# Two cross attentions: the norm of the rows of batches 1 to 7 moves from ScalarE to GpSimd

### What is the reference?

```
h   = (x[b] - mean(x[b])) * rsqrt(var(x[b]) + 1e-5)      # over the 256 columns: the norm
q   = h @ Wq (+ bq)
k,v = ctx[b] @ Wk (+ bk), ctx[b] @ Wv (+ bv)             # 64 rows of context, 16 heads
p   = softmax(q k^T / sqrt(head))
x[b] = x[b] + (p v) @ Wo (+ bo)                          # in x1 times a gate of the batch
```

### Which lines change?

In both cross attentions the step `apply` leaves the program of ScalarE and is put into that of GpSimd, at the same place of the list. The first batch's `xn` is made before the section, so only batches 1 to 7 are affected. The formula becomes `(x + neg_mean) * rstd`, so `neg_mean` is now only the mean times -1, and one small GpSimd instruction for each batch goes away. In x0 the bias addition stays behind it in the same step.

```diff
@@ x0, GpSimd (x1 is the same but without the bias lines) @@
                                 link(nc.gpsimd.tensor_tensor(out=rstd[:], in0=var_eps[:], in1=half_neg[:], op=ALU.pow))
-                                link(nc.gpsimd.tensor_tensor(out=neg_mean[:], in0=mv[:, :, 0], in1=rstd[:], op=ALU.mult))
-                                nc.gpsimd.tensor_scalar(neg_mean[:], neg_mean[:], -1.0, 1.0, ALU.mult, ALU.mult)\
+                                nc.gpsimd.tensor_scalar(neg_mean[:], mv[:, :, 0], -1.0, 1.0, ALU.mult, ALU.mult)\
                                     .then_inc(C["rstd_ready"], 1)
                             elif kind == "apply":
                                 b = arg[0]
+                                if b == 0:
+                                    pool.sem_inc(C["xn_ready"], QT)
+                                else:
+                                    pool.wait_ge(C["rstd_ready"], b + 1)
+                                    pool.wait_ge(C["rows_ready"], b)
+                                for t in range(QT if b else 0):
+                                    nc.gpsimd.tensor_scalar(xn[:, t, :], x_tile(b, t), neg_mean[:, t:t + 1], rstd[:, t:t + 1],
+                                                            ALU.add, ALU.mult).then_inc(C["xn_ready"], 1)
                                 if n == 1:
                                     pool.wait_ge(C["bias_in"], 1)
                                 pool.wait_ge(C["xn_ready"], n * QT)
@@ x0 and x1, ScalarE @@
-                            elif kind == "apply":
-                                b = arg[0]
-                                act.wait_ge(C["rstd_ready"], n)
-                                if b == 0:
-                                    act.sem_inc(C["xn_ready"], QT)
-                                else:
-                                    act.wait_ge(C["rows_ready"], b)
-                                for t in range(QT if b else 0):
-                                    nc.scalar.activation(xn[:, t, :], x_tile(b, t), ACT.Identity, bias=neg_mean[:, t:t + 1],
-                                                         scale=rstd[:, t:t + 1]).then_inc(C["xn_ready"], 1)
```

More of the change, by code:

```diff
@@ L1580, in _ @@
                                 link(nc.gpsimd.tensor_tensor(out=rstd[:], in0=var_eps[:], in1=half_neg[:], op=ALU.pow))
-                                link(nc.gpsimd.tensor_tensor(out=neg_mean[:], in0=mv[:, :, 0], in1=rstd[:], op=ALU.mult))
-                                nc.gpsimd.tensor_scalar(neg_mean[:], neg_mean[:], -1.0, 1.0, ALU.mult, ALU.mult)\
+                                nc.gpsimd.tensor_scalar(neg_mean[:], mv[:, :, 0], -1.0, 1.0, ALU.mult, ALU.mult)\
                                     .then_inc(C["rstd_ready"], 1)
+                            elif kind == "apply":
+                                b = arg[0]
+                                if b == 0:
+                                    pool.sem_inc(C["xn_ready"], QT)
+                                else:
+                                    pool.wait_ge(C["rstd_ready"], b + 1)
+                                    pool.wait_ge(C["rows_ready"], b)
+                                for t in range(QT if b else 0):
+                                    nc.gpsimd.tensor_scalar(xn[:, t, :], x_tile(b, t), neg_mean[:, t:t + 1], rstd[:, t:t + 1],
+                                                            ALU.add, ALU.mult).then_inc(C["xn_ready"], 1)
                             elif kind == "quant":
@@ L1716, in _ @@
                                     exp_of(waiting.pop())
[L1717 to L1726, removed]
                             elif kind == "context":
```

### Where does the old version spend its time?

One profiled execution on the slowest core, in us unless ns is written; L12 is line 12 of the kernel. 1 busy time (PEld: TensorE's weight loads), 2 busy tenths in 40 slices (PEclk: granted clock), 3 DMA queues, 4 the chain that ended last, 5 costly groups with the idle time before them and its releaser, 6 DMA issues. The chain is left out here.

```text
span 3040.8 us, 39486 instructions
## 1 busy us (share of the span) xinstructions
PE 2791.8 (92%) x15410; PEld 1637.0 (54%) x15410; DVE 1567.6 (52%) x2597; ACT 1101.4 (36%) x1448; POOL 619.3 (20%) x787
## 2 busy tenths in 40 slices
PE   6999997986899998799989999899999899999999
PEld 3445443553233322366668888545555467776555
DVE  4667775884788888433111111267776444453322
ACT  2444444541555655312112222134444343331110
POOL 1334334431123221100400000212110122220000
PEclk8899999998999999899999999989999899999999
DMA  6325222101011111210135555435233100000000
GB/s 89 48 36 71 30 29 71 47 1 44 29 52 52 38 36 36 87 56 14 55 120 181 182 183 182 84 42 64 43 51 43 60 2 23 11 1 7 14 14 21
DMA packets 152814, 171.04 MB, mean 56 GB/s; under 512 B 25916, under 2 KB 139324, under 8 KB 152636
## 3 DMA queue, kind: packets, MB, share of 16 engines
q1 hardware_dynamic: 147672, 154.28, 22.1%
q0 software_dynamic: 4992, 14.69, 1.5%
HBM read 88.42 MB, written 25.17 MB: 37 GB/s over the span
## 5 line engine op out<-in xcount | busy, mean ns | idle before, releaser
L963 DVE TENSOR_REDUCE a1Mx<-ps 128x2 f32<-128x1024 f32 x256 | 306.4, 1211 | 49.1 <-PE ps L756 44.6
L843 ACT ACTIVATE a1Pt<-ps 128x1024 f32<-128x1024 f32 x256 | 256.6, 1022 | 162.8 <-PE ps L734 162.6
L963 DVE TENSOR_REDUCE a0Mx<-ps 128x4 f32<-128x512 f32 (+2 forms) x192 | 197.3, 1039 | 84.6 <-PE ps L716 83.3
L963 DVE TENSOR_REDUCE a2Mx<-ps 128x4 f32<-128x512 f32 (+2 forms) x192 | 197.2, 1040 | 72.3 <-PE ps L716 72.2
L843 ACT ACTIVATE a0Pt<-ps 128x1024 f32<-128x1024 f32 (+1 forms) x192 | 164.0, 879 | 109.7 <-PE ps L739 108.2
L843 ACT ACTIVATE a2Pt<-ps 128x1024 f32<-128x1024 f32 (+1 forms) x192 | 164.1, 880 | 105.4 <-PE ps L716 105.4
L2358 ACT ACTIVATE e_hT<-ps,e_b 128x256 f32<-128x256 f32 x192 | 80.5, 470 | 300.7 <-PE ps L2322 300.7
L2331 PE MATMUL ps<-e_w,e_hT 128*128 128x256 f32 x768 | 172.2, 382 | 12.2 <-ACT e_hT L2358 12.2
L716 PE MATMUL ps<-mask_q,identb 128*128 128x128 bf16 (+2 forms) x704 | 176.8, 251 | 0.0
L2322 PE MATMUL ps<-e_xsT,e_w 128*128 128x256 f32 x768 | 171.4, 382 | 2.4 <-DMA e_w<-L_ffn_W 2.4
L2331 PEld LDWEIGHTS ps<-e_w,e_hT 128*128 128x128 f32 x768 | 143.9, 190 | 36.7 <-ACT e_hT L2358 18.1
(11 more groups left out here) (325 smaller groups left out, 5091.2 us busy)
## 6 DMA issues: line engine op xcount, KB each, us to landing
e_w<-L_ffn_W SPq DMA_DIRECT2D x48, 1024.0 KB, 7.4
a0Q<-a0parts SPq DMA_DIRECT2D x64, 128.0 KB, 4.2
a0K<-a0parts SPq DMA_DIRECT2D x64, 128.0 KB, 5.8
a1Q<-a1parts SPq DMA_DIRECT2D x128, 64.0 KB, 2.6
a1K<-a1parts SPq DMA_DIRECT2D x128, 64.0 KB, 2.6
a2Q<-a2parts SPq DMA_DIRECT2D x64, 128.0 KB, 4.2
a2K<-a2parts SPq DMA_DIRECT2D x64, 128.0 KB, 5.5
sorted_rows<-x0zeros SPq DMA_DIRECT2D x8, 768.0 KB, 4.0
```

The costliest lines, as they stand in the source:

```text
L843: nc.scalar.activation(to[:, hs[0]:hs[-1] + 1, 0:w], unit_view(bank, len(hs), w), ACT.Exp, scale=1.0 / math.sqrt(HD)).then_inc(A["exp_done ...
L963: nc.vector.reduce_max(cols, unit_view(bank, len(hs), w), AX.X).then_inc(A["max_done"], 1)
```

### How fast was the old version?

| | |
|---|---|
| time, median of 3 runs | 3041.82 us (3031.96 to 3045.12) |
| profiled execution, its own time | 3042.4 us |
| span of the profile | 3040.8 us |
| TensorE (PE) busy | 2791.8 us, 92% |
| VectorE (DVE) busy | 1567.6 us, 52% |
| ScalarE (ACT) busy | 1101.4 us, 36% |
| GpSimd (POOL) busy | 619.3 us, 20% |
| granted TensorE clock, mean of the run | 0.967 |
| x0 and x1 in the span | about 478 to 680 us and 2424 to 2720 us |

### What did the forecast say?

The prediction took TensorE's in-order queue to bound both cross attentions. It summed 3041.8 + 22 (x0's late transposes) - 1 (x1's opening) = 3063 us and predicted 3062 us, range 3053 to 3068 us.

### Faster or slower?

Run time went up by 1.1%.

The changed kernel took 3076.66 us (median, 3060.42 to 3080.67) beside 3043.47 us for the kernel before. The ratio is 1.0114 with a 95% interval of 1.0075 to 1.0153, about 35 us slower (the two medians lie 33 us apart). The forecast was slower, 3062 us, with a range that ended at 3068 us: the direction held, the size did not.

The account below looks back on a forecast made before the run.

Parts of the forecast that it names:

- Main cause: x0: GpSimd reaches the norm only behind tile 2's product, ending about 541.7 us; transposes wanted at 538.04 start 3.7 us late.
- 6 x 3.7 = +22 us: x0, batches 2 to 7: each transpose starts 3.7 us late and shifts everything behind it in TensorE's queue, +22 us.
- almost nothing catches up: x0: everything behind the late transpose shifts, and the next product depends on scores from that queue, so no time returns.
- The strongest counter-case: x0: TensorE's small waits for ScalarE and VectorE vanish, absorbing most lateness; about 3048 us; chance of within 0.5% 0.16.
- freeing ScalarE brings little: Both loops: ScalarE loses 2.06 us per batch, but TensorE does not wait for it there, so little comes back.
- x1's loop costs nothing: x1's loop: the norm would end at 2556.5 us, before the transpose at 2561.61 us, so no cost.
- x1's opening: Opening of x1: ScalarE's norm no longer stands ahead of copies TensorE waits for (0.81 us); about -1 us once.

### Why was the prediction right in direction and too small in size?

The changed kernel is about 35 us slower because GpSimd finishes the norm of x0 some 3.6 us after TensorE wants it, in six batches, and because TensorE then works for a few microseconds behind each of these gaps at half its clock. In x0's loop that is 21.4 us of waiting and 13.8 us of slower matmuls.

- **Main cause, right.** In x0 GpSimd reaches the norm only behind its product of tile 2 of the batch, so xn comes after TensorE wants it. The forecast said that the transposes would start 3.7 us late in each of six batches, 22 us in all. Measured: six new waits of 3.8 to 4.2 us, and 21.4 us more idle time of TensorE in the loop of x0. When GpSimd did the same norm ahead of that product, the kernel took 3037.44 us beside 3038.28 us before the change, and the loop of x0 162.7 us beside 162.5 us. So the place in the queue is the cause, not the engine.
- **Wrong: the price of a late start.** The forecast shifted everything behind the gap and took the later work at the durations of before. The step that failed is "6 x 3.7 = +22 us" as the whole cost. TensorE had run x0's loop at a granted clock of 1.00; after each gap there was a stretch at 0.50. In four of the six the transposes and the output matmuls took 1.97 and 5.6 to 5.7 us instead of 1.07 and 3.69 us; the first two lost less. That is 13.8 us more busy time for the same matmuls, which makes 35.2 us with the waiting. With the gap filled by 16 small matmuls whose output is thrown away, and the norm as late as ever, the kernel was only 19 us slower than before the change instead of 35, and the loop took 182.9 us at a granted clock of 1.00 instead of 197.7 us at 0.91.
- **Right: almost nothing catches up.** TensorE's small waits for ScalarE, 1.0 and 0.4 us per batch, stayed in place behind the gap. Only its waits for VectorE just ahead of the transposes, 1.6 us in the whole loop, went into the gap. The strongest counter-case, that the small waits vanish and give most of the time back, did not happen. GpSimd's products behind the norm came later too, and no matmul waited for them.
- **Right in effect, not as worded: freeing ScalarE brings little.** The forecast said that ScalarE is not what TensorE waits for in the loops. In x0's loop TensorE did wait for it, 5.4 and 2.2 us in all, but these waits did not shrink without the norm on ScalarE (5.9 and 2.2 us).
- **Right: x1's loop costs nothing**, since its transposes stand behind a longer piece of TensorE's work: 329.23 us before, 329.24 us after. In one batch GpSimd's norm ended at 2590.96 + 2.16 = 2593.1 us, 5.1 us before TensorE took it at 2598.27 us.
- **Right in kind, small in size: x1's opening.** It was forecast at -1 us, and shortened by 2.6 us in the changed kernel and 2.2 us with x1 changed alone. One part is the wait for ScalarE's copies, 0.23 us instead of 0.81 us; another is that TensorE no longer waits for ScalarE's program to let it transpose the first batch (9.78 us before, 2.62 us behind GpSimd's signal after), though its keys then wait 5.44 us for ScalarE's copy of the context instead of 0.96 us.
- The range was too narrow above for the same reason: no case in it had the clock fall in x0's loop.

### What carries over to other kernels?

When a step moves to another in-order engine, find the instruction that now stands ahead of it and what that one waits for; an engine that is 80% idle can still reach the step too late. Compare the new end with the moment the consumer wants it. If the consumer is TensorE at its full clock, price a gap of 4 us as the gap plus the work behind it at half the clock (here 21 us of waiting in six gaps brought 14 us more), and try the order of the queue before giving up on the engine.

### What did the runs show of the hardware that was not expected?

- Gaps of 3.8 to 4.2 us in x0's loop, six of six, came with a stretch at half the granted clock, which ended 3 to 6 us after TensorE resumed. With half of the norm on each engine, one gap of 3.15 us did so too, and of five gaps of 2.72 us two did and three did not. What decides it for the shorter ones was not tested.
- Sixteen small bfloat16 matmuls in the gap, 3.63 us for all of them, were enough to keep the clock at 1.00 in all six batches.
- Four GpSimd instructions of 128x256 floats with two per-partition operands took 2.16 us, ScalarE's four 2.06 us; for this operation the two engines are nearly alike. With the gap filled, GpSimd's bias addition ran beside the transposes and the output matmuls, and these took 1.09 and 3.62 us, as fast as without it.
